# A two-layer decoder on eight cores: masks of neighbouring key tiles side by side, one batch's masks moved off TensorE, and a new order of the mixers

## The chip, the cores and the metric

One Trainium2 chip, eight cores, one batch of the output per core. Every core runs the same program without talking to the others. The metric is the device time of the slowest core in microseconds. A core has TensorE (PE; its weight loads are PEld), VectorE (DVE), ScalarE (ACT), GpSimd (POOL) and SyncE (SP, which here only issues transfers).

## The reference, cut to what matters

`x` is (8, 256, 128). Two layers, each a mixer, a cross attention and a feed-forward, with a residual and a layer norm behind each:

```python
x = ln(x + mlstm(x))                       # "a" in the kernel: 8 heads, gated, decaying memory
x = ln(x + attention(x, ctx, mask))        # "b": 16 heads of 8, keys masked by mask[q, k]
x = ln(x + soft_moe(x))                    # "c": dispatch = softmax over the BATCH axis
x = ln(x + wide_attention(x))              # "d": 16 heads, values of 64
x = ln(x + attention(x, ctx, causal))      # "e": 16 heads of 8, causal
x = ln(x + ffn(x))                         # "f"

score = where(mask == 0, -inf, q @ k.T / sqrt(8));  weights = softmax(score)
logits = einsum('bmd,dnp->bmnp', x, phi);  dispatch = softmax(logits, axis=0)
combine = softmax(logits over all 64*32 slots of one token)
```

The softmax over the batch axis is why each core computes a and b for all eight batches, its own first, and from c on only its own batch.

## The kernel before, in words

Seven stages follow one another; between stages all engines meet at a barrier. The **mixers** (a and b, about 305 us), the **MoE** (c), the two attentions d and e, and the ffn.

**Mixers.** One list of operations, `MixerOrder.work`, is made once: each operation such as `b.key2` has a number in `STARTS`, each batch an offset in `PACE` (for a and for b), and the list is sorted by their sum. Each engine walks that list and issues its own part of every operation in that order, so it is the queue order of PE, DVE, ACT, POOL and SP at once; an engine that waits holds up all that stands behind it. Small PSUM results go through a ring of four banks (`take`, `fill`, in list order), the big score tiles through two pairs of banks (`pair_use`).

- a: `a.gates` (SP, line 833) loads 1 MB of gate maxima into one of three tiles W; `a.causal` (POOL, 931) adds the causal term; `a.decay` (ACT, 1013) takes exponentials; `a.scores0` to `2` (PE 1249, DVE 1105 and 1117) multiply scores in; `a.outputs` (PE 1264, ACT 1021) and `a.by_token` (PE 1273, DVE from 1126) and `a.head_norm` (POOL 950, DVE 1141, 1146) finish the heads, `a.result` and `a.apply` the norm. Before the scores, `a.store` writes split parts of q and k to DRAM (839) and `a.load` reads them back stacked, in eight transfers (640). `g.x` (SP, 825) loads 1 MB of x, which `a.result` needs first.
- b: `b.max0` to `7` compute masked row maxima: PE writes scores of 48 rows in two halves of the array into two banks (line 1330), then either PE adds the mask, one 512-column product of the identity with `maskq` for each bank (1337), and DVE takes one maximum for each bank (1175), or DVE adds the mask and takes the maximum in one custom instruction for each 256 columns (1179). `masked_by_tensor` chooses the first for batches below `TENSOR_MASKS`. The maxima go back as an extra row of q (`b.max_row`, `b.mrow`). `b.key0` to `3` compute the scores again by key, two key tiles each: four products of 49 rows (1362), then two mask products of 128 rows (1365); ACT exponentiates (1068), `b.values` multiplies by the values (1378, in four 32-column groups of the array), and `b.by_token`, `b.turn_out`, `b.output` finish.

**MoE's end.** PE's loop over 32 units writes logits (428), waits for DVE's maximum over the batches (366), subtracts it (437), ACT exponentiates (320). POOL sums over the batches, DVE inverts and scales (350); `slots_of` (448) waits for `weights_done`. After the loop: `less_max(31)`, then for q = 0 to 3 `logits_by_slot(q)` (482: logits for the combine weights; 485: minus the token's own maximum, which waits for `less_top_done` of DVE, 373), with `experts` (459) and `slots_of` in between, then `combine` (498). POOL builds the `stacks` that d needs (1549, 1555) as soon as its own last sum is done. PE ends the stage with `wait_picks` and sixteen filler products (`stay_busy`, 1591).

**e.** For each of four groups and two query tiles: scores (1987), causal mask (1994), DVE maximum (1880); later the same by key (2035 and the mask behind it).

Of the kernel before, what the change touches and what calls it, by code (L numbers as in the profile page):

```python
# [26 lines left out]
B, S, D = 8, 256, 128  # L27
P = 128
# [167 lines left out]
def moe(nc, x_all, w, held, stacks):  # L196
# [11 lines left out]
    with ExitStack() as outer:  # L208
# [7 lines left out]
        with ExitStack() as ctx:  # L216
# [38 lines left out]
            with nc.Block() as block:  # L255
# [12 lines left out]
                def _(pool):  # L268
# [5 lines left out]
                    for u in range(UNITS - 2):  # L274
# [133 lines left out]
                def _(pe):  # L408
# [63 lines left out]
                    less_max(UNITS - 1)  # L472

                    def logits_by_slot(q):
# [41 lines left out]
                    mm = combine(range(8, CH))  # L516
# [6 lines left out]
class Gates:  # L523
# [111 lines left out]
def stack_rows(sp, dst, half, parts, windows, landed):  # L635

    (slot, _), (row, _), (_, n) = parts.ap
    for i, (first, step) in enumerate(windows):
# [3 lines left out]
            .then_inc(landed, 16)  # L642


TENSOR_MASKS = 4


def masked_by_tensor(b, n):
# [1659 lines left out]
```

## Time and profile before

| | us |
|---|---|
| three runs | 525.25, 526.1, 562.35 |
| median | 526.1 |
| profiled execution, its own time | 527.55 |
| its span on the slowest core (core 3) | 525.7 |
| spans of the eight cores | 516.6 to 525.7 |

Busy share of the span on core 3: PE 80%, PEld 47%, DVE 65%, ACT 48%, POOL 39%. A stage has its own limit, so these shares say little about any one stage. A busy PE is a modelled time (matmuls overlap); the distance from the start of one group of matmuls to the start of the next is what a group costs PE while it runs without a pause. The time around the span is 527.55 - 525.7 = 1.85 us.

### The profile page before, as it was taken

The numbers are of one execution on the slowest core, as the hardware profiler recorded it, in microseconds if no ns is written. First come the engines' busy times: TensorE is split into PE (matmuls) and PEld (weight loads), VectorE is DVE, ScalarE is ACT, GpSimd is POOL, SyncE is SP. The second block draws the span as 40 slices with busy tenths as digits, with TensorE's granted clock in tenths as the row PEclk, the third lists the DMA queues.
The fourth block names the chain that finished last, engine by engine and source line by source line (L and its number), as shares of the span: only waits on it lengthen the run. The fifth ranks groups of instructions, "written<-read, shape, count | busy, mean of one in ns | idle before, by whom it ended". The sixth has DMA issues, their size and how long they took to land. (4 is left out here: it accounts for less than half of the span.)

```text
span 525.7 us, 10146 instructions; the slowest of 8 cores (516.6 to 525.7 us)
## 1 busy us (share of the span) xinstructions
PE 421.5 (80%) x3564; PEld 249.0 (47%) x3564; DVE 340.6 (65%) x902; ACT 252.6 (48%) x494; POOL 206.8 (39%) x252
## 2 busy tenths in 40 slices
PE   4504666668799999999999679999999988978871
PEld 2302344424244344444334379888876744554341
DVE  0302677889988675877784329999998249454622
ACT  0108676775665566667656424434443045502420
POOL 3026876795305020221111109999998050000000
PEclk9756567878799999999999969999998989998997
DMA  7395764664620312222300064111110000100000
GB/s 163 92 241 145 203 172 131 183 159 138 213 62 11 91 42 62 75 69 63 101 2 2 2 188 126 42 61 41 57 47 22 0 12 0 48 1 1 2 2 11
DMA packets 37389, 40.51 MB, mean 77 GB/s; under 512 B 4082, under 2 KB 30690, under 8 KB 36954
## 3 DMA queue, kind: packets, MB, share of 16 engines
q1 hardware_dynamic: 36538, 37.59, 26.6%
q10 hardware_dynamic: 800, 2.26, 1.2%
q8 instruction: 29, 0.48, 0.4%
q14 instruction: 22, 0.18, 0.1%
HBM read 33.08 MB, written 6.68 MB: 76 GB/s over the span
## 5 line engine op out<-in xcount | busy, mean ns | idle before, releaser
L1068 ACT ACTIVATE m_E<-m_Sc 128x1024 f32<-128x1024 f32 x64 | 62.1, 1023 | 22.9 <-PE m_Sc L1365 22.7
L428 PEld LDWEIGHTS c_L<-held_c_phi,c_xT 128*128 128x128 f32 x512 | 62.1, 195 | 2.4
L428 PE MATMUL c_L<-held_c_phi,c_xT 128*128 128x128 f32 x512 | 63.2, 278 | 0.0
L320 ACT ACTIVATE c_E<-c_L 128x1024 f32<-128x1024 f32 x32 | 32.8, 1024 | 50.2 <-PE c_L L437 48.2
L1179 DVE CUSTOM_DVE_ANT_0 m_masked_out<-m_ring,m_maskq 128x256 bf16<-128x256 f32 x128 | 45.9, 421 | 13.6 <-PE m_ring L1330 13.6
L1175 DVE TENSOR_REDUCE m_mx<-m_ring 128x2 f32<-128x512 f32 x64 | 40.8, 683 | 14.0 <-PE m_ring L1337 13.1
L1013 ACT ACTIVATE m_W<-m_W,m_bs 128x128 f32<-128x128 f32 (+1 forms) x128 | 45.8, 444 | 0.0
L366 DVE TENSOR_REDUCE c_M<-c_L 128x128 bf16<-128x1024 f32 x32 | 37.6, 1175 | 8.5 <-PE c_L L428 8.4
L278 POOL TENSOR_TENSOR c_half_sum<-c_E 128x512 f32<-128x512 f32 x30 | 38.0, 1268 | 12.0 <-ACT c_E L320 9.8
L931 POOL TENSOR_TENSOR m_W<-m_W,m_future 128x1024 f32<-128x1024 f32 x16 | 37.6, 2361 | 12.0 <-DMA m_W<-gates_g_dram 12.0
L1105 DVE SCALAR_TENSOR_TENSOR m_W<-m_Sc,m_W 128x1024 f32<-128x1024 f32 x16 | 19.6, 1223 | 31.5 <-PE m_Sc L1249 30.2
L1365 PE MATMUL m_Sc<-m_maskk,held_identb 128*128 128x512 bf16 x128 | 38.8, 384 | 0.0
L1378 PE MATMUL m_ring<-m_E,m_bV 128*32 128x256 f32 x512 | 34.0, 385 | 0.6 <-issue 0.2
L1330 PE MATMUL m_ring<-m_bk,m_bq 48*128 48x256 bf16 x256 | 25.2, 280 | 9.0 <-DVE m_mx L1175 5.9
L345 DVE RECIPROCAL c_Rz<-c_Zs 128x128 f32<-128x128 f32 x32 | 30.1, 941 | 0.0
L1249 PE MATMUL m_Sc<-m_aq,m_ak 48*128 48x128 bf16 (+1 forms) x128 | 11.5, 302 | 22.8 <-issue 22.8
L915 POOL TENSOR_TENSOR m_zu<-m_z,m_bparts 128x512 f32<-128x512 f32 x8 | 9.2, 1156 | 50.1 <-ACT m_bparts L1040 50.1
L1362 PE MATMUL m_Sc<-m_bq,m_bk 49*128 49x256 bf16 x256 | 25.1, 274 | 0.3 <-ACT m_E L1068 0.3
L1264 PE MATMUL m_ring<-m_W,m_aV 128*32 128x256 f32 (+1 forms) x256 | 15.9, 403 | 10.0 <-DVE m_W L1117 10.0
L1330 PEld LDWEIGHTS m_ring<-m_bk,m_bq 48*128 48x128 bf16 x256 | 8.1, 95 | 31.9 <-issue 22.6
L279 POOL TENSOR_TENSOR c_half_sum<-c_half_sum 128x256 f32<-128x256 f32 x30 | 21.9, 729 | 2.4
L959 POOL TENSOR_TENSOR m_xres<-x_all,held_b_bo 128x256 f32<-128x256 f32 x8 | 5.8, 725 | 41.0 <-DVE mb_ve L168 41.0
(322 smaller groups left out, 858.8 us busy)
## 6 DMA issues: line engine op xcount, KB each, us to landing
m_W<-gates_g_dram SPq DMA_DIRECT2D x8, 1024.0 KB, 7.8
m_b_parts<-m_bparts SPq DMA_DIRECT2D x16, 256.0 KB, 3.7
c_We<-in_c_W SPq DMA_DIRECT2D x16, 256.0 KB, 2.6
m_bq<-m_b_parts SPq DMA_DIRECT2D x32, 96.0 KB
m_bk<-m_b_parts SPq DMA_DIRECT2D x32, 96.0 KB
m_a_parts<-m_aparts SPq DMA_DIRECT2D x32, 64.0 KB, 2.2
m_aq<-m_a_parts SPq DMA_DIRECT2D x32, 48.0 KB
m_ak<-m_a_parts SPq DMA_DIRECT2D x32, 48.0 KB
```

Of the source, the lines that this page charges most:

```text
L278: ch.link(pool.tensor_tensor(half_sum[:], e[:, 0:4], e[:, 4:8], ALU.add))
L320: act.activation(E[:, u % KEPT], L[:, u % RING], ACT.Exp).then_inc(exp_done, 1)
L366: dve.tensor_reduce(M[:, u % RING], L[:, u % RING].rearrange("p b n -> p n b"), AX.X, ALU.max)
L428: mm = pe.matmul(L[:, u % RING, b, :], xT[:, b, tt * P:(tt + 1) * P], phi[:, c * P:(c + 1) * P], start=b % 4 == 0, stop=True, skip_group_c ...
L931: pool.tensor_tensor(W[b % NW][:, :, dst], W[b % NW][:, :, src], future[:, :].unsqueeze(1).broadcast_to([P, NH, P]), ALU.add)\
L1013: ins = act.activation(W[b % NW][:, h, cols], W[b % NW][:, h, cols], ACT.Exp, bias=bs[:, b % 2, kt, h:h + 1], scale=-1.0)
L1068: act.activation(E[:, (2 * g + kt) % 4, :, :], Sc[:, i, :].rearrange("p (j q) -> p j q", j=GJ), ACT.Exp, scale=SCALE).then_inc(pair_free[i ...
L1175: dve.tensor_reduce(mx[:, qt, col:col + 2], src.rearrange("p (c k) -> p c k", c=2), AX.X, ALU.max).then_inc(done, 1)
L1179: ins = dve.tensor_tensor_reduce(masked_out[:, i, c, :], src[:, c * S:c * S + S], maskq[:, qt, :], 1.0, -BIG, ALU.add, ALU.max, accum_out= ...
L1330: mm = pe.matmul(dst[:, c * S:(c + 1) * S], q[rows, 2 * g + c, qt * P:(qt + 1) * P], k[rows, 2 * g + c, :], start=c == 0, stop=not by_tens ...
L1365: mm = pe.matmul(Sc[:, i, 512 * half:512 * half + 512], identb[:, :], maskk[:, kt].rearrange("p c q -> p (c q)"), start=False, stop=True, ...
L1378: mm = pe.matmul(dst[32 * j:32 * j + 32, 0:S], bV[b % NB][:, kt, GJ * g + j, :], E[:, (2 * g + kt) % 4, j, :], start=kt == 0, stop=kt == 1 ...
```

## The change

Five edits.

1. `TENSOR_MASKS` goes from 4 to 3: the maxima of batch 3 are masked on DVE.
2. In `b.key`, the mask of key tile 1 is written first (with `start=True`) and its scores are added to it, so that the masks of key tiles 0 and 1 stand next to each other in PE's queue. The same for odd `b.max` of the batches that PE masks, and for query tile 1 and key tile 1 in e.
3. `STARTS` and `PACE` are replaced, and with them the order of all five queues in the mixers. In SP's queue `g.x` moves from behind `g.store` to behind `a.load` of batch 0 (past `a.gates` of batches 0 and 1, `a.store` and `a.load` of batch 0), and `b.store` of batch 0 goes ahead of `a.load` of batch 4. In DVE's queue `a.by_token` of each batch now stands behind that batch's own three `a.scores` (from batch 1 on with `a.result` of the batch before in between); before, the next batch's first scores stood ahead of it.
4. In the MoE, the four products of `logits_by_slot(0)` go ahead of `less_max(31)`; the part that needs `less_top_done` stays behind it.
5. In the MoE, POOL waits for all 32 `weights_done` of DVE before it builds the stacks.

```diff
@@ moe, gpsimd
+                    pool.wait_ge(weights_done, UNITS)
                     stacks.build(pool, 0)
@@ moe, tensor
-                    less_max(UNITS - 1)
-                    def logits_by_slot(q):
+                    def logits_by_slot(q, less=True):
...
+                        if less:
+                            less_top_of(q)
+                    def less_top_of(q):
                         for half in range(2):
...
+                    logits_by_slot(0, less=False)
+                    less_max(UNITS - 1)
                     pe.wait_ge(onesb_done, 1)
                     pe.wait_ge(less_top_done, TT)
-                    logits_by_slot(0)
+                    less_top_of(0)
                     logits_by_slot(1)
@@ the order
-    "g.masks0": 0, "g.project0": 113.7, "g.scan0": 198.6, "a.qk0": 644.9, "a.split1": 698.4, "a.split0": 724.8,
-    "a.split2": 734.9, "g.turn0": 812.1, "a.causal0": 812.1, "g.store0": 870.2, "a.causal1": 882.6, "a.decay0": 902.9,
-    "a.decay1": 949.2, "a.decay2": 975.3, "a.scores0": 991.4, "a.scores1": 1001.4, "g.x0": 1020.1,
-    "a.values0": 1023.8, "a.scores2": 1076.2, "a.outputs0": 1140.5, "a.by_token0": 1196.8, "a.scale0": 1204.4,
-    "a.head_norm0": 1279.8, "a.turn0": 1356.7, "a.gates0": 1392.4, "a.result0": 1433.2, "b.k0": 1443.6,
...
+    "g.masks0": 0, "g.project0": 1122.6, "g.scan0": 1332.5, "a.split0": 1506.3, "a.qk0": 1512, "a.split2": 1527.8,
+    "a.split1": 1534.6, "g.turn0": 1537.6, "a.causal0": 1648.5, "a.causal1": 1651.8, "a.decay0": 1708.8,
+    "a.decay1": 1712.1, "a.scores0": 1772.6, "a.decay2": 1781.6, "a.scores1": 1789.5, "a.values0": 1806.9,
+    "a.scores2": 1807.9, "g.store0": 1814.1, "a.scale0": 1845.2, "a.outputs0": 1847.9, "a.by_token0": 1871.2,
+    "a.head_norm0": 1919.3, "a.turn0": 1960.5, "a.gates0": 1975.8, "a.result0": 1996.5, "a.store0": 2087.1,
+    "b.x_turn0": 2088.7, "a.apply0": 2094.8, "a.load0": 2161.9, "b.k0": 2164.3, "b.q0": 2187.5, "b.split0": 2211.2,
+    "b.split1": 2225, "g.x0": 2238.4, "b.split2": 2276.5, "b.max0": 2483.5, "b.max1": 2498, "g.context0": 2501.1,
+    "b.max2": 2533.3, "b.max3": 2556, "b.max4": 2581.3, "b.max5": 2623.5, "b.value0": 2652.1, "b.max6": 2663.3,
+    "b.max7": 2682.8, "b.max_row0": 2715.2, "b.store0": 2789.4, "b.key0": 2841.2, "b.key1": 2869.8,
...
-PACE = {"a": (0, 194.9, 366.8, 545.7, 747.3, 1018.4, 1182, 1358.6),
-        "b": (0, 306.4, 665.3, 1007.5, 1357.8, 1706.1, 2055.1, 2406.3), "g": (0,)}
+PACE = {"a": (0, 177.2, 324.2, 481.6, 636.7, 796.4, 945.1, 1103),
+        "b": (0, 265.2, 531.4, 792.8, 1052.8, 1319.5, 1576.2, 1845.3), "g": (0,)}
-TENSOR_MASKS = 4
+TENSOR_MASKS = 3
@@ mixers, tensor, by_key (b.max, and e's two loops, in the same way)
+                        mask_first = kt == 1
+                        def mask():
+                            for half in range(2):
+                                mm = pe.matmul(Sc[:, i, 512 * half:512 * half + 512], identb[:, :],
+                                               maskk[:, kt].rearrange("p c q -> p (c q)"), start=mask_first,
+                                               stop=not mask_first, skip_group_check=True)
+                            return mm
+                        if mask_first:
+                            mask()
                         for c in range(2):
                             for half in range(2):
...
+                                               q[rows, 2 * g + c, :], start=c == 0 and not mask_first,
+                                               stop=c == 1 and mask_first, skip_group_check=True)
+                        if not mask_first:
+                            mm = mask()
                         mm.then_inc(pair_full[i], 1)
```

## Rows read from the trace of the kernel before

**Rows 1.** The head of the page: span and instructions.
```profile
span 525.7 us, 10146 instructions; the slowest of 8 cores (516.6 to 525.7 us)
```

**Rows 2.** Busy time by stretch: length, each engine's busy us, clock, DMA.
```profile
44.50:106.16 61.66, 41.80 (x324) 25.42 (x324) 44.31 (x107) 44.73 (x128) 45.92 (x46) 0.72 0.64 171
106.16:150.00 43.84, 33.69 (x246) 15.21 (x246) 39.92 (x90) 27.32 (x76) 24.30 (x26) 0.81 0.58 165
...
187.35:208.74 21.39, 21.39 (x189) 8.43 (x186) 13.22 (x30) 12.74 (x22) 3.65 (x4) 1.00 0.23 63
208.74:226.98 18.24, 17.44 (x175) 7.92 (x172) 13.89 (x75) 13.05 (x24) 3.65 (x4) 1.00 0.28 75
```

**Rows 3.** Waits of PE from 150 to 299: us in total, times, longest.
```profile
PE m_ring L1397 <- DVE m_mx L1179: 2.2, 3, 0.7
...
PE m_ring L1378 <- issue: 0.2, 1, 0.2
```

**Rows 4.** Page's groups of DVE: count, busy us, mean ns, idle before.
```profile
L1179 DVE CUSTOM_DVE_ANT_0 m_masked_out<-m_ring,m_maskq 128x256 bf16<-128x256 f32 x128 | 45.9, 421 | 13.6 <-PE m_ring L1330 13.6
L1175 DVE TENSOR_REDUCE m_mx<-m_ring 128x2 f32<-128x512 f32 x64 | 40.8, 683 | 14.0 <-PE m_ring L1337 13.1
```

**Rows 5.** Timeline of PE at 238: start, length, line, tiles, count.
```profile
237.84 0.40 PE L1330 MATMUL m_ring<-m_bk,m_bq 48*128 48x256 bf16 x4
238.05 0.40 PE L1362 MATMUL m_Sc<-m_bq,m_bk 49*128 49x256 bf16 x4
238.38 0.60 PE L1365 MATMUL m_Sc<-m_maskk,held_identb 128*128 128x512 bf16 x2
238.92 0.39 PE L1362 MATMUL m_Sc<-m_bq,m_bk 49*128 49x256 bf16 x4
```

**Rows 6.** Timeline of PE at 159.
```profile
159.14 0.61 PE L1337 MATMUL m_ring<-m_maskq,held_identb 128*128 128x512 bf16 x2
159.58 0.38 PE L1282 MATMUL m_ring<-held_ident,x_all 128*128 128x128 f32 x2
```

**Rows 7.** Timeline of SP and POOL, 23 to 41; the page's W loads.
```profile
23.05 0.56 SPq L825 DMA_DIRECT2D x_all<-in_x  x1
24.81 0.39 SPq L833 DMA_DIRECT2D m_W<-gates_g_dram  x1
36.79 1.55 SPq L640 DMA_DIRECT2D m_aq<-m_a_parts  x2
35.96 4.64 POOL L931 TENSOR_TENSOR m_W<-m_W,m_future 128x1024 f32<-128x1024 f32 x2 [9.41 <-DMA m_W<-gates_g_dram]
m_W<-gates_g_dram SPq DMA_DIRECT2D x8, 1024.0 KB, 7.8
```

**Rows 8.** Timeline of PE, DVE and POOL at the MoE's end.
```profile
394.23 0.60 PE L437 MATMUL c_L<-c_M,c_minus 128*128 128x512 bf16 x2 [1.23 <-DVE c_pm L367]
395.52 3.22 PE L482 MATMUL c_L<-c_xT,held_c_phi 128*128 128x256 f32 x8 [0.69 <-issue]
399.38 1.95 PE L482 MATMUL c_L<-c_xT,held_c_phi 128*128 128x256 f32 x8
408.37 0.71 PE L448 MATMUL c_ST<-c_E,x_all 128*128 128x128 f32 x4
416.61 3.62 PE L1591 MATMUL c_L<-stacks_pick,held_identb 128*128 128x512 bf16 x16
404.69 0.58 DVE L350 TENSOR_TENSOR c_E<-c_E,c_Rz 128x128 f32<-128x128 f32 x1
395.68 2.65 POOL L1549 MEMSET stacks_pick<- 128x3072 bf16 x1
405.51 0.18 POOL L1560 TENSOR_TENSOR stacks_ones<-held_ident 128x1 f32<-128x1 f32 x1
```

**Rows 9.** Timeline of PE and ACT at 50: outputs of batch 0.
```profile
49.94 1.51 PE L1264 MATMUL m_ring<-m_W,m_aV 128*32 128x256 f32 x32 [1.39 <-DVE m_W L1117]
51.51 0.60 ACT L1021 ACTIVATE m_aOs<-m_ring 128x512 f32<-128x512 f32 x1 [0.26 <-PE m_ring L1264]
```

More of the change, by code:

```diff
@@ L1326, in maxima, with mask @@
                     banks = [fill(pe, f"b.max{n}", b, f".{half}") for half in range(2)]
+                    mask_first = by_tensor and n % 2 == 1
+                    mask_last = by_tensor and not mask_first
+                    def mask(dst):
+                        return pe.matmul(dst, identb[:, :], maskq[:, qt].unsqueeze(1).broadcast_to([P, 2, S]),
+                                         start=mask_first, stop=mask_last, skip_group_check=True)
+                    if mask_first:
+                        for dst, _ in banks:
+                            mask(dst)
                     for c in range(2):
@@ L1357, in by_key @@
                         pe.wait_ge(pair_free[i], use)
+                        mask_first = kt == 1
[5 more added lines that the diff above has]
+                            return mm
+                        if mask_first:
+                            mask()
                         for c in range(2):
@@ L1982, in _, with mask @@
                         pe.wait_ge(v_read, 2)
+                    mask_first = causal and qt == 1
+                    mask_last = causal and not mask_first
+                    def mask():
+                        for half in range(2):
+                            dst = Sc[:, u % 2, 512 * half:512 * half + 2 * keys].rearrange("p (c k) -> p c k", c=2)
+                            mm = pe.matmul(dst[:, :, keys - P:keys], identb[:, :], held["causal_q"][:, qt],
+                                           start=mask_first, stop=mask_last, skip_group_check=True)
+                        return mm
+                    if mask_first:
+                        mask()
                     for c in range(2):
@@ L1987, in _ @@
                             mm = pe.matmul(Sc[:, u % 2, at:at + keys], qst[rows, 2 * g + c, qt * P:(qt + 1) * P],
-                                           kst[rows, 2 * g + c, 0:keys], start=c == 0, stop=not causal and c == 1,
-                                           skip_group_check=True)
-                    if causal:
-                        for half in range(2):
-                            dst = Sc[:, u % 2, 512 * half:512 * half + 2 * keys].rearrange("p (c k) -> p c k", c=2)
-                            mm = pe.matmul(dst[:, :, keys - P:keys], identb[:, :], held["causal_q"][:, qt],
-                                           start=False, stop=True, skip_group_check=True)
+                                           kst[rows, 2 * g + c, 0:keys], start=c == 0 and not mask_first,
+                                           stop=not mask_last and c == 1, skip_group_check=True)
+                    if mask_last:
+                        mm = mask()
                     mm.then_inc(max_full, 1)
@@ L2030, in by_key, with mask @@
                         nq = P if short else S
+                        mask_first = causal and kt == 1
+                        mask_last = causal and not mask_first
+                        def mask():
+                            for half in range(2):
+                                dst = Sc[:, kt, 512 * half:512 * half + 2 * nq].rearrange("p (n q) -> p n q", n=2)
+                                mm = pe.matmul(dst[:, :, 0:P], identb[:, :], held["causal_k"][:, kt],
+                                               start=mask_first, stop=mask_last, skip_group_check=True)
+                            return mm
+                        if mask_first:
+                            mask()
                         for c in range(2):
@@ L2035, in by_key @@
                                 mm = pe.matmul(Sc[:, kt, at:at + nq], kst[rows, 2 * g + c, kt * P:(kt + 1) * P],
-                                               qst[rows, 2 * g + c, S - nq:S], start=c == 0,
-                                               stop=not causal and c == 1, skip_group_check=True)
-                        if causal:
-                            for half in range(2):
-                                dst = Sc[:, kt, 512 * half:512 * half + 2 * nq].rearrange("p (n q) -> p n q", n=2)
-                                mm = pe.matmul(dst[:, :, 0:P], identb[:, :], held["causal_k"][:, kt], start=False,
-                                               stop=True, skip_group_check=True)
+                                               qst[rows, 2 * g + c, S - nq:S], start=c == 0 and not mask_first,
+                                               stop=not mask_last and c == 1, skip_group_check=True)
+                        if mask_last:
+                            mm = mask()
                         mm.then_inc(scores, 1)
```

20 lines of the change are left out of this document (7 added, 13 removed), and 10 rows, old and new, of the table STARTS.

## The prediction

> **What bounds the kernel now.** I read the head of the page first: the span is 525.7 us [rows 1], so the profiled execution's 527.55 us have 1.85 us around it. Then the busy time by stretch: the mixers fill 305 us, and they have two regimes. From 44 to 106 no engine is full (DVE 44.31 of 61.66 us, POOL 45.92), and from 106 to 150 DVE is (39.92 of 43.84) [rows 2]. From 150 to 299 the maxima, keys and values of batch after batch run, and there PE sets the pace. The list of PE's waits shows it best: seven rows, from 2.2 down to 0.2 us, add up to 6.6 us in 149 [rows 3]. DVE in turn has waited 13.6 and 14.0 us ahead of the two kinds of maxima [rows 4]. A reader should see in the two last rows of the stretches that one batch of b takes 18.24 us where DVE masks the maxima ahead, and 21.39 where PE does, with DVE at 13 to 14 us in both [rows 2].
>
> **The change, part by part.** The sum is made against the profiled execution, 527.55 us; the median of the three runs, 526.1, is 1.45 us lower, and I carry the difference over to it.
>
> *Masks side by side.* The price is read from starts, since PE's busy times overlap. Four products of 48 rows followed by four of 49 take 0.21 us to the next start; the same four followed by 128-row masks take 0.33; two masks followed by 49-row products take 0.54 [rows 5], and followed by 128-row work 0.44 [rows 6]. So each change between half-array and whole-array work costs 0.10 to 0.12 us. I sorted both lists by start plus pace and counted the changes in PE's queue (48 or 49 rows, 128 rows, 32 columns as three kinds): from the first `b.key` on, 241 before and 183 after; 8 more vanish earlier, where DVE is the bound, and count nothing. 58 x 0.10 = 5.8 us off. Bounds: 0 if PE stops being the bound, 58 x 0.12 = 7.0.
>
> *Batch 3's masks.* Sixteen mask products leave PE at 0.44 / 2 = 0.22 us each [rows 6]: 3.5 us off; the difference of the two stretches, 21.39 - 18.24 = 3.2, agrees [rows 2]. DVE gets 32 custom instructions at 45.9 / 128 = 0.36 for 16 maxima at 40.8 / 64 = 0.64 [rows 4]: 11.5 - 10.2 = 1.3 us more. DVE has room, but only four ring banks lie between the engines and PE already waits for DVE's maxima before a transpose [rows 3]; I charge all 1.3 us. Bounds of the two edits' PE part together: 0 and 10.5 off.
>
> *The new order, start.* The 1 MB of x goes behind batch 0's stack in SP's queue. Before, x is issued at 23.05 and the first W at 24.81, and POOL gets W at 35.96, 11.15 us later; the median of eight W loads is 7.8 [rows 7]. That gives 3.4 us; if x took half of the 11.15, 5.6. The loads of batch 0's stack, issued from 36.79 [rows 7], were behind the same two megabytes. x now stands ahead of `a.store` and `a.load` of batch 1, so what batch 0 gains batch 1 can give back: the lower bound is 0. I take 4.0, between the two readings. x itself is covered: its first reader, `a.result` of batch 0, stands in DVE's queue behind batch 1's scores, whose stack is issued after x. If that cover failed, DVE would wait a load's 7.8 us once.
>
> *The new order, a.* All five queues move in the stretch where nothing is full. DVE's 17.4 us of idle from 44 to 106 [rows 2] can shrink or grow. `b.store` of batch 0 is now ahead of `a.load` of batch 4 on SP, so a late split holds up batch 4's scores, and `a.scale` and `a.head_norm` hold POOL's `a.causal` of a later batch in the same way as before. No row prices this. I take 0, between 5 off and 5 on: a third of that idle.
>
> *MoE's end.* Now `less_max(31)` waits 1.23 us, and the eight passes of `logits_by_slot(0)` follow 0.69 us after it and take 3.22 us, against 1.95 for the same eight at 399.38 [rows 8]. After the change they run in that gap, and PE comes earlier to `slots_of(15)`, at 408.37 before. That needs DVE's last weights, which end at 404.69 + 0.58 = 405.27 [rows 8]: at most 3.1 us off. What follows it up to the end of `combine`, 416.61 - 408.37, stays, so the output is ready near 413.5. But POOL starts the stacks at 405.27 instead of 395.68 and needs 405.51 - 395.68 = 9.8 us, to 415.1; `wait_picks` holds PE until then, and the sixteen fillers take 3.62 [rows 8]: 418.7 against 416.61 + 3.62 = 420.2. So 1.5 us off, and what is late next is POOL. Bounds 0 and 3.1.
>
> *e.* By key, each of four groups loses one change, 0.4 us at most; I count 0.2, with bounds 0 and 0.4.
>
> Sum: -5.8 - 3.5 + 1.3 - 4.0 + 0 - 1.5 - 0.2 = -13.7 us. 527.55 becomes 513.85, and the median 526.1 becomes **512.4 us**. A difference of 2%, 10.5 us, is about what a measurement of this kernel can tell from no change.
>
> **Rivals.**
>
> *DVE is the bound of the b part.* In the 18.24 us of a batch PE's weight loads are busy 7.92 us, 43%, and DVE 13.89, 76% [rows 2]. If DVE with its four banks sets the pace, the PE work taken away returns nothing, and batch 3 costs 1.3: -4.0 + 1.3 - 1.5 - 0.2 = -4.4, 521.7 us. Against it speak DVE's 27.6 us of waits for PE and PE's 6.6 [rows 3, 4]; for it, that DVE would fill 84% of a batch shortened to 16.5. Chance 0.13. The Trainium skill (Perfetto Trace Analysis, "Identifying the Most-Contended Engine") says that the busy share of matmuls misjudges how near TensorE is to its limit, that the share of weight loads is to be read, and that the engine with the highest occupancy comes first. By that rule this rival would be the forecast; the waits in this trace say otherwise.
>
> *The masks do not come to stand together.* Key tile 1's mask must wait until ACT has freed its pair of banks; if PE waits between the two masks, the saved change is lost: 13.7 - 5.8 = 7.9 off, 518.2 us. Against it: no row among PE's waits from 150 on names ACT's exponentials [rows 3]. Chance 0.05.
>
> *DVE waits for its own chain in a; this is the slower one.* `a.by_token` now stands right behind its own batch's scores, so DVE waits until PE has made the outputs (1.51 us), ACT has copied them (0.60) [rows 9] and PE has turned them (four like the two that take 0.38 [rows 6], some 0.6): 2.7 us for each batch, and up to twice that at the lower of PE's two clocks, 1.2 GHz (the mean share granted from 44 to 106 is 0.72 [rows 2]). Before, the next batch's scores filled this. Eight batches: 22 to 43 us, in the middle 33, on top of the rest: 526.1 - 13.7 + 33 = 545 us. It decides from 24 us of new idle on, 3.0 for every batch. Against it: DVE idles 17.4 us in that stretch already [rows 2], and in the new list from batch 4 on maxima of b stand between scores and `a.by_token`. Chance 0.09. In the milder form only four batches pay, 4 x 3.8 = 15 us: 527.6 us, chance 0.12.
>
> **How the numbers follow.** The forecast has 0.61; its own range is 503 to 519, from its terms' bounds less the unlikely case that all go one way. The range to hold 8 in 10 reaches over the first two rivals: **503 to 524**. Faster by over 2% (below 515.6): most of the forecast's own range, 0.57. Within 2%: the rest of it with the rivals at 518.2, 521.7 and 527.6, 0.33. Slower: the third rival's full form with a little more for an order that misfits elsewhere, 0.10.
>
> **What would show it.** Masks: in PE's timeline a group of keys reads four, four masks, four, with 0.33, about 0.86 and 0.22 to 0.33 us from start to start, and a batch of b takes about 16.6 us in the stretches, with DVE's waits ahead of the maxima smaller. If PE's waits from 150 on grow beyond 12 us on DVE's maxima, the first rival holds. Start: POOL's first W about 32, DVE's first scores of a about 41. If DVE's first `a.by_token` of batches 0 to 3 show waits on PE over 3 us each and the first `b.max` comes later than 106, the third holds. MoE: no wait of 1.23 us between the last two subtractions, fillers ending 1.5 us earlier after the stage's start, with PE waiting for POOL's picks. The forecast is wrong if the mixers' end doesn't come at least 8 us earlier.

## The result, and the profile after

The changed kernel takes 537.4 us (median of four runs, 535.0 to 539.1), the kernel before 528.2 beside it: a ratio of 1.016, with a 95% interval of 1.011 to 1.021. The forecast was 512.4 with a range of 503 to 524, so the time went the other way, by 9 us, and 25 us from the forecast. (Ratios leave out the disturbed runs that medians still hold, so the two can differ a little.)

The head of the page answers [rows 1]:

```profile
span 533.2 us, 10163 instructions; the slowest of 8 cores (522.4 to 533.2 us)
```

To see where the time went I took the same marks on all eight cores of each kernel's profiled execution and averaged the stretches between them, which removes most of the scatter of one core's start. The marks: **first scores** is DVE's first `scores` instruction (`m_W<-m_Sc,m_W`); **first row** and **last row** are ACT's copies of the row of maxima of batch 0 and 7 (`m_nmT<-m_ring`); **MoE** is its first matmul; **d done** is PE's first transpose of stage e; **end** is the core's span.

```
us, mean of 8 cores   to first   to first  to last  to MoE  to d    to end   end
                      scores     row       row              done
before                43.7       87.8      148.2    24.2    166.1   52.2     522.3
changed               41.7      102.0      137.5    25.5    166.7   53.3     526.7
difference            -2.0      +14.2      -10.7    +1.3    +0.6    +1.1     +4.4
```

The mean of the cores rises by 4.4 us, and the metric, which takes the slowest core, by twice that: the slowest core stands 6.5 us above the mean after (533.2 against 526.7) and 3.4 us before. The other three runs after have such a distance too, 5.5 to 9.8 us. Why the cores spread more is open; the account below is of the mean.

So the part that the prediction worked out in detail, the steady part from the first to the last row of maxima, gained even more than forecast (10.7 us against 5.8 + 3.5 - 1.3 = 8.0, though by other shares, as the last part shows). All of it and more is lost before, in the stretch where the first mixers run, to which the prediction gave 0. The stretches of one core (core 2, the slowest after the change) show the same; columns as in [rows 2]. Before, from the first batch's scores to the fifth's:

```profile
45.45:93.19 47.74, 31.27 (x249) 19.21 (x246) 34.87 (x78) 34.16 (x98) 34.60 (x34) 0.71 0.66 172
```

After:

```profile
43.52:107.33 63.81, 37.39 (x264) 22.00 (x260) 45.52 (x98) 36.14 (x100) 37.04 (x40) 0.63 0.50 150
...
202.12:219.18 17.06, 16.77 (x174) 8.23 (x170) 14.83 (x77) 12.85 (x24) 3.66 (x4) 1.00 0.29 80
219.18:236.33 17.15, 16.86 (x178) 8.30 (x172) 14.83 (x77) 12.85 (x24) 3.66 (x4) 1.00 0.28 78
```

The first line is the same stretch; the two others are batches 2 and 3 of the second mixers, 17.06 and 17.15 us where [rows 2] have 21.39 and 18.24.

What became longer shows when DVE's groups from 38 to 175 us are set side by side (line, tiles, shapes, count | busy us, mean ns | idle before). After:

```profile
L1111 DVE SCALAR_TENSOR_TENSOR m_W<-m_Sc,m_W 128x1024 f32<-128x1024 f32 x16 | 19.5, 1217 | 18.3 <-PE m_Sc L1255 17.6 <-DVE m_W L1111 0.7
...
L1152 DVE SCALAR_TENSOR_TENSOR m_ahn<-m_ahn,mh_rstd,m_lnbs 128x128 f32<-128x128 f32 x14 | 16.9, 1250 | 1.4 <-POOL mh_rstd L956 1.3
L173 DVE TENSOR_SCALAR x_all<-ma_r,ma_mv,ma_rstd 128x128 f32<-128x128 f32 x12 | 12.1, 1049 | 0.6
...
L1147 DVE SCALAR_TENSOR_TENSOR m_ahn<-mh_r,mh_mv,m_lnws 128x128 f32<-128x128 f32 x14 | 4.2, 344 | 0.0
```

Before, the same core and stretch:

```profile
L1141 DVE SCALAR_TENSOR_TENSOR m_ahn<-mh_r,mh_mv,m_lnws 128x128 f32<-128x128 f32 x16 | 10.0, 665 | 0.6 <-DVE m_W L1117 0.5 <-DVE m_W L1105 0.2
L1146 DVE SCALAR_TENSOR_TENSOR m_ahn<-m_ahn,mh_rstd,m_lnbs 128x128 f32<-128x128 f32 x16 | 6.7, 462 | 0.3
L173 DVE TENSOR_SCALAR x_all<-ma_r,ma_mv,ma_rstd 128x128 f32<-128x128 f32 x12 | 5.8, 526 | 0.0
```

The instructions are the same ones, on the same shapes (14 of 16 were recorded after the change). The second step of `head_norm` (L1146, now L1152) went from 462 to 1250 ns, the apply of the norm (L173) from 526 to 1049, while the first step (L1141, now L1147) fell from 665 to 344. An instruction of fixed size with a changing mean is being held by something. The timelines of DVE and POOL at 53 us say by what:

```profile
53.37 0.61 DVE L1147 SCALAR_TENSOR_TENSOR m_ahn<-mh_r,mh_mv,m_lnws 128x128 f32<-128x128 f32 x2
54.40 4.83 DVE L1152 SCALAR_TENSOR_TENSOR m_ahn<-m_ahn,mh_rstd,m_lnbs 128x128 f32<-128x128 f32 x2 [0.43 <-POOL mh_rstd L956]
59.16 1.21 DVE L1111 SCALAR_TENSOR_TENSOR m_W<-m_Sc,m_W 128x1024 f32<-128x1024 f32 x1
...
53.54 0.75 POOL L956 TENSOR_TENSOR mh_rstd<-mh_ve,mh_half 128x2 f32<-128x2 f32 x1 [1.52 <-DVE mh_ve L168]
54.25 0.19 POOL L934 COPY m_bs<-gates_bT 128x16 f32<-128x16 f32 x1
54.40 4.69 POOL L937 TENSOR_TENSOR m_W<-m_W,m_future 128x1024 f32<-128x1024 f32 x2
```

POOL takes the square root for the norm, and its next work in the new list is the causal addition of the batch two ahead: two instructions of 128x1024, 2.35 us each. The root releases DVE's second step at the same moment, and DVE's two instructions, 0.35 us each when alone, last as long as POOL's two (4.83 and 4.69 us). They are not idle time: no list of waits shows them, only their duration does. While they stand, the next batch's scores stand behind them.

### The profile page after: what moved, and what is told of

It reads as the page before. It is cut to its first block and busy times, and to the rows that moved or that the text cites. A ratio compares the mean times of both kernels' runs of the same rounds, so it can differ in the third digit from the quotient of the medians.

```text
span 533.2 us, 10163 instructions; the slowest of 8 cores (522.4 to 533.2 us)
## 1 busy us (share of the span) xinstructions
PE 419.6 (79%) x3548; PEld 253.5 (48%) x3548; DVE 356.3 (67%) x950; ACT 252.4 (47%) x494; POOL 207.1 (39%) x252
## 5 line engine op out<-in xcount | busy, mean ns | idle before, releaser
L1185 DVE CUSTOM_DVE_ANT_0 m_masked_out<-m_ring,m_maskq 128x256 bf16<-128x256 f32 x160 | 57.3, 419 | 9.3 <-PE m_ring L1346 9.3
L937 POOL TENSOR_TENSOR m_W<-m_W,m_future 128x1024 f32<-128x1024 f32 x16 | 37.3, 2353 | 3.9 <-DMA m_W<-gates_g_dram 3.9
L1181 DVE TENSOR_REDUCE m_mx<-m_ring 128x2 f32<-128x512 f32 x48 | 30.7, 683 | 9.0 <-PE m_ring L1346 5.8
L1377 PE MATMUL m_Sc<-m_maskk,held_identb 128*128 128x512 bf16 x128 | 33.3, 382 | 0.0
L907 POOL TENSOR_TENSOR m_azu<-m_az,m_aparts 128x256 f32<-128x256 f32 x8 | 5.4, 670 | 42.5 <-issue 42.5
L1255 PEld LDWEIGHTS m_Sc<-m_aq,m_ak 48*128 48x128 bf16 x128 | 5.5, 115 | 32.0 <-issue 27.9
```

The lines of the kernel that those rows point to most:

```text
L937: pool.tensor_tensor(W[b % NW][:, :, dst], W[b % NW][:, :, src], future[:, :].unsqueeze(1).broadcast_to([P, NH, P]), ALU.add)\
L1181: dve.tensor_reduce(mx[:, qt, col:col + 2], src.rearrange("p (c k) -> p c k", c=2), AX.X, ALU.max).then_inc(done, 1)
L1185: ins = dve.tensor_tensor_reduce(masked_out[:, i, c, :], src[:, c * S:c * S + S], maskq[:, qt, :], 1.0, -BIG, ALU.add, ALU.max, accum_out= ...
L1377: mm = pe.matmul(Sc[:, i, 512 * half:512 * half + 512], identb[:, :], maskk[:, kt].rearrange("p c q -> p (c q)"), start=mask_first, stop=n ...
```

## The experiments

Two theories. **Theory 1:** the new order puts DVE's head norm and norm apply under POOL's causal additions, and DVE stands still for a whole POOL instruction each time. **Theory 2,** the prediction's third rival: DVE waits for its own products, since `a.by_token` stands right behind its batch's scores. The table of all runs comes behind the texts.

**The order, alone and left out.** *x1* is the changed kernel with STARTS and PACE of before; *x2* is the kernel before with the new STARTS and PACE.

> The changed kernel with the order of before (its list of starts and paces): the masks side by side, three batches masked by TensorE and the MoE's end stay. If the new order is what cost the time, this is about 10 us faster than the kernel before: near 517 to 519 us, with the stretch from the first batch's scores to the fifth's back at 48 us (64 in the changed kernel) and the part from the first row of maxima to the last still 8 to 9 us shorter than before. If the masks or the MoE's end cost it, this stays above the kernel before, 530 us or more.

> The kernel before with the new list of starts and paces alone. If the order is the cause: slower than the changed kernel, 543 to 549 us, since it pays the 16 us between the first and the fifth batch's scores and has none of the gain of the masks. If the order is innocent and another edit costs the time: at or below the 528 us of before.

Measured: x1 521.3 us, ratio to before 0.988 (0.980 to 0.996); x2 541.3 us, 1.025 (1.017 to 1.032). First scores to first row 87.6 and 101.7 us. The order costs the 14 us, whatever else is changed, and the other edits gain with either order. x1 was expected at 517 to 519 and gained less; x2 came out just under its 543 to 549.

**POOL's additions in smaller pieces,** the new order kept: quarters (*x3*), later halves (*w4*) and eighths (*z4*):

```
-  pool.tensor_tensor(W[b % NW][:, :, dst], W[b % NW][:, :, src], future...broadcast_to([P, NH, P]), ALU.add)
+  for h in range(0, NH, 2):          # 4: halves, 1: eighths
+      ins = pool.tensor_tensor(W[b % NW][:, h:h + 2, dst], W[b % NW][:, h:h + 2, src], ..., ALU.add)
+  ins.then_inc(arg_done, 1)          # as before, once for the whole addition
```

> The changed kernel, with each of POOL's 16 additions of the causal mask made by four instructions of two heads (128x256 each) instead of one of 128x1024. Theory 1, that VectorE's instructions with operands in SBUF stand still for as long as one such POOL instruction runs: the second step of the head norm (mean 1250 ns) and the apply of the norm (mean 1049 ns) fall back towards 500 ns, some 10 to 16 us less busy time on DVE, and the run gains 6 to 14 us: 523 to 531. Theory 2, that VectorE waits for its own chain of products, since by_token stands right behind its own batch's scores: the stretch from first to fifth scores stays at 60 us or more, and the run at 535 us or more.

> The changed kernel with each causal addition made by two instructions of four heads (128x512). If VectorE's step waits out one POOL instruction: its mean under one is about 1.3 us (2450 ns under a whole addition, 832 under a quarter, 560 under an eighth), and the run lies between the changed kernel's 537 and the quarters' 517, near 522 to 528. If only the total of POOL's time counted, it would be 537 or more.

> The changed kernel, with each causal addition made by eight instructions of one head (128x128). If the 6.7 us that the quarters left (first to fifth scores 53.8 us against 47.1 before) are still VectorE standing under POOL's instructions: the head norm's second step, 832 ns under a quarter, falls to about 550 and the stretch to 50 us, if POOL's larger total does not hold up the scores. If they are VectorE's wait for its own products: the stretch stays at 53 us or more, and the run at 517 to 521.

Measured: halves 522.5 us, 0.988 (0.979 to 0.997); quarters 517.2, 0.981 (0.974 to 0.988); eighths 518.6, 0.981 (0.975 to 0.988). The quarters came out better than the 523 to 531 expected, the halves as expected. DVE's second step at the same place, with POOL's additions that start at the same moment (those that start before 60 us are counted), here in halves:

```profile
56.90 2.67 DVE L1153 SCALAR_TENSOR_TENSOR m_ahn<-m_ahn,mh_rstd,m_lnbs 128x128 f32<-128x128 f32 x2 [0.42 <-POOL mh_rstd L957]
56.90 3.81 POOL L938 TENSOR_TENSOR m_W<-m_W,m_future 128x512 f32<-128x512 f32 x3
```

The same two timelines in quarters:

```profile
54.24 1.60 DVE L1153 SCALAR_TENSOR_TENSOR m_ahn<-m_ahn,mh_rstd,m_lnbs 128x128 f32<-128x128 f32 x2 [0.42 <-POOL mh_rstd L957]
54.24 5.61 POOL L938 TENSOR_TENSOR m_W<-m_W,m_future 128x256 f32<-128x256 f32 x8
```

And in eighths:

```profile
54.93 1.06 DVE L1153 SCALAR_TENSOR_TENSOR m_ahn<-m_ahn,mh_rstd,m_lnbs 128x128 f32<-128x128 f32 x2 [0.42 <-POOL mh_rstd L957]
54.93 5.50 POOL L938 TENSOR_TENSOR m_W<-m_W,m_future 128x128 f32<-128x128 f32 x13
```

Over the eight cores, 48 such steps overlap an addition in each of the four kernels. With POOL's instruction at 2357, 1277, 729 and 457 ns, the step takes 2441, 1355, 818 and 551 ns, always POOL's duration and 78 to 94 ns; with POOL idle it takes 349 in all four. From first scores to first row the kernels need 102.0, 94.9, 91.2 and 89.2 us, and 87.8 before. POOL's total grows (37.3 us busy in 16 instructions, 44.4 in 64), and the kernel becomes faster: what counts is the length of one instruction. Theory 1 holds.

Theory 2 is not out. DVE's busy and idle time from first scores to first row, mean of the cores, parts the two:

```
us                     before  changed  halves  quarters  eighths
DVE busy               68.6    78.6     71.2    67.3      63.5
DVE idle               19.2    23.3     23.7    23.9      25.7
  for its own products 1.6     11.6     10.7    9.3       10.1
  for the next scores  9.9     1.8      1.8     1.8       1.8
```

Of the 14 us some 10 are longer instructions and some 4 idle time. In that idle time the waits for DVE's own products rise by 10 us, as Theory 2 has it, while the waits for the next scores fall by 8. Smaller pieces leave both where they are. So the 1.4 us that the eighths keep is a balance, DVE busy 5.1 us less than before and idle 6.5 more, and not the price of the waits. The test set down for the eighths went the way of Theory 2: from the first batch's scores to the fifth's they take 53.3 us (47.1 before, 63.8 changed, 53.8 in quarters), and the run lies in the 517 to 521 set down for it. That stretch alone is no fair measure, since the new order puts more into it: each batch's `a.by_token` ahead of the next batch's scores. One thing beside the two theories is open: TensorE's mean granted clock, made up of its two levels, 1.2 and 2.4 GHz, falls from 0.77 to 0.68 of full speed in this stretch (0.74 with eighths), where PE is busy 62% of the time against 68% before. How much of the waits for products comes from that was not tried alone.

**POOL's order alone.** *x7* moves only `a.causal` in the new list, ahead of the square root (starts 1590 and 1594); *z3* does that with quarters; *y2* is the kernel before, in which POOL alone walks the new list.

> The changed kernel, in whose list of starts only a.causal is placed earlier, so that POOL adds the causal mask of batch b+2 ahead of the square root for batch b's head norm instead of right behind it. Theory 1: the collision with the head norm's second step is gone, its mean falls from 1250 ns to below 600, and the run gains 5 us or more if the root does not come later for it: 520 to 532. Theory 2 (VectorE waits for its own products): within 2 us of the changed kernel's 537.

> The changed kernel with both cures: the causal additions in four instructions each and, in POOL's list, ahead of the square root for the head norm. If what is left of the loss after the quarters (517 us) is collisions: faster still, 512 to 516. If it is VectorE's wait for its own products, or if the later root costs as much as the collisions left: 516 to 522.

> The kernel before, in which POOL alone goes by the new list and every other engine by the old one. Theory 1, if POOL's order by itself brings the additions over VectorE's steps: DVE's head norm and norm apply take 8 us or more of added time and the run is slower, 532 to 545 us. If it is VectorE's own order that makes it wait (theory 2): 525 to 530, as before.

Measured: x7 531.1 us, 1.006 (1.001 to 1.010); z3 540.6, 1.022 (1.016 to 1.029); y2 552.4, 1.044 (1.036 to 1.052). x7 lies in the 520 to 532 hoped for, but by luck: the second step is free (427 ns in the mean), yet the first step now stands under the additions (five of 16, at 2263 ns, on one core), and first scores to first row is 103.2 us, no less than in the changed kernel. What it gains lies elsewhere (table below), and I have no cause for it. With quarters, where 512 to 522 was expected, the same move is a loss of some 4% against quarters alone (1.022 and 0.981): the root stands behind the additions, and DVE waits for it. DVE's waits in z3 from 38 to 150 us (us in total, times, longest):

```profile
DVE m_ahn L1153 <- POOL mh_rstd L957: 14.8, 4, 4.8
...
DVE x_all L173 <- POOL ma_rstd L957: 5.5, 1, 5.5
```

y2 shows that POOL's list by itself is enough to bring the collision, into the step that DVE's old order has there (DVE's groups, 38 to 175 us):

```profile
L1162 DVE SCALAR_TENSOR_TENSOR m_ahn<-mh_r,mh_mv,m_lnws 128x128 f32<-128x128 f32 x12 | 15.1, 1301 | 0.6 <-DVE m_W L1138 0.5 <-DVE m_W L1126 0.2
L173 DVE TENSOR_SCALAR x_all<-ma_r,ma_mv,ma_rstd 128x128 f32<-128x128 f32 x10 | 11.4, 1184 | 0.0
```

Not all of y2's 24 us, more than the 532 to 545 expected, is collision: its first mixers lose 16 and its steady part 6 us. The other engines, left in the old order, then wait for POOL's new one; on core 2 from 100 to 190 us ACT waits 18.0 us in two times for POOL's causal additions. How the loss divides I did not work out. Moving work within a queue exchanges one hold for another; cutting the instruction removes it.

**Quarters in the order of before.** *x6* is the kernel before with quarters, *x5* the changed kernel with the order of before, x late, and quarters.

> The kernel before with POOL's causal additions in four instructions each, and nothing else. Theory 1: 2 to 5 us faster than before, by the same 5 to 6 us of DVE's head norm steps. Otherwise: the same within 1 us, or slower by the 7 us more that POOL is busy.

> The changed kernel with the order of before, x loaded behind batch 0's stack, and POOL's causal additions in four instructions each. In the order of before some of VectorE's head norms already stood under these additions (its first step took 665 ns in the mean, 345 in the changed kernel). Theory 1 (VectorE stands still under a POOL instruction with large operands in SBUF): these go down towards 345 and 460 ns, some 5 to 6 us of DVE's busy time, and as DVE is the bound only in a part of that stretch, 2 to 5 us are won: 517 to 520. If the gain of the quarters was something of the new order alone: the 522.6 us without them, or 2 us more, for POOL's additions take 44 us in place of 37.

Measured: x6 529.6 us, 1.002 (0.997 to 1.008); x5 521.0, 0.987 (0.977 to 0.996), against x4's 522.6. The expected 2 to 5 us can't be seen: x6 gains nothing, and the 1.6 us of x5 lie within the intervals. In the order of before the collisions are few (four first steps at 1460 ns on one core), and with quarters they become shorter but more: over all cores the first step goes from 617 to 511 ns in the mean and the second from 494 to 562, so that DVE's busy time from first scores to first row falls by 0.6 us only (68.6 to 68.0). So quarters are no gain in themselves; they mend the new order.

**The load of x.** *x4* is x1 with only `g.x` moved behind `a.load` of batch 0 (start 1735); *z5* is x3 with `g.x` moved back to the front (start 1815).

> The changed kernel with the order of before, in which only the load of x is moved behind the load of batch 0's stack, as in the new order. It parts the start from the rest of the order. If the start's gain is real and kept: 2 to 4 us less than the same kernel without the move, 514 to 517 us, with POOL's first causal addition near 32 us instead of 36. If batch 1 or a later load gives it back: the same time within 1 us.

> The changed kernel with quarters, in which only the load of x goes back ahead of batch 0's store and load. If the late x is what is left of the loss: first to second scores 13.4 us back to 9 to 10, first scores to first row of maxima 91.2 us to 87 to 88, first scores 1 to 2 us later, in all 1 to 3 us less than the kernel with quarters: 514 to 516. If it is VectorE's wait for its own products: first scores to first row stays at 90 to 91, and the run at 517 to 519.

Measured: x4 522.6 us, 0.993 (0.989 to 0.996); z5 519.3, 0.982 (0.973 to 0.991). x4 has its first scores 1.3 us sooner than x1 (41.4 against 42.7) and its second batch's scores 13.2 us behind them instead of 9.2: batch 1's stack is issued at 42.15 in x1 and at 46.27 in x4 (SP's timelines on core 2), behind x. In x1:

```profile
42.15 1.38 SPq L646 DMA_DIRECT2D m_aq<-m_a_parts  x2
```

In x4:

```profile
38.47 0.44 SPq L831 DMA_DIRECT2D x_all<-in_x  x1
...
46.27 1.38 SPq L646 DMA_DIRECT2D m_aq<-m_a_parts  x2
```

The first row comes at 132.6 us instead of 130.3 (mean of the cores): the gain is given back, and more in these traces, though the times can't be told apart. In the new order it does not matter where x stands: z5 needs 90.9 us from first scores to first row with 13.5 between the first two batches, as x3 does (91.2 and 13.4). That is what was set down for Theory 2, and the timeline of DVE on core 2 shows it at this place:

```profile
49.29 0.17 DVE L1133 TENSOR_TENSOR m_den<-m_ring,gates_emT 128x16 f32<-128x16 f32 x1 [3.73 <-PE m_ring L1280]
...
53.19 1.60 DVE L1153 SCALAR_TENSOR_TENSOR m_ahn<-m_ahn,mh_rstd,m_lnbs 128x128 f32<-128x128 f32 x2 [0.42 <-POOL mh_rstd L957]
54.71 1.21 DVE L1112 SCALAR_TENSOR_TENSOR m_W<-m_Sc,m_W 128x1024 f32<-128x1024 f32 x1
```

DVE waits 3.73 us for PE's outputs of batch 0, makes its head norm, and only then, without a pause, comes to the second batch's scores, which stand behind it in the new list.

**The other edits, each alone** on the kernel before: masks side by side in the mixers (*z6*), three batches masked by TensorE (*z7*, `TENSOR_MASKS = 3`), the MoE's end (*z8*).

> The kernel before with one edit: in the mixers' maxima and key tiles the masks of neighbouring tiles stand side by side (in the whole-chip order of before, four batches masked by TensorE). The prediction's term: 58 changes of mode at 0.10 us, 5.8 us off, 520 to 522 beside 526 to 528 of before; the part from the first row of maxima to the last shrinks by 5 to 6 us. If PE's starts hide part of the change of mode: 2 to 4 us off. If DVE sets that part: nothing.

> The kernel before with one edit: TensorE masks the maxima of three batches instead of four. The prediction's term: 3.5 us of PE off, 1.3 us of DVE on, 2.2 us off in all, 524 to 526 beside 526 to 528. If batch 3 still overlaps DVE's work of the first mixers: nothing or 1 us more.

> The kernel before with the edits at the MoE's end alone (the first logits before the last subtraction, POOL's stacks after the last weights). The prediction's term: 1.5 us off. By the runs so far: the MoE's output 1.0 to 1.4 us sooner after its start, 0.4 us lost until the next stage starts, and the next stage some 1 us longer, so nothing within 1 us in all.

Measured: 0.998 (0.995 to 1.001), 0.998 (0.994 to 1.002) and 1.000 (0.997 to 1.004): none can be told from no change by its time. The traces are sharper, since the steady part repeats to a few hundredths of a microsecond on every core. The stretches of batches 2 and 3 in z6:

```profile
190.86:211.44 20.58, 20.26 (x185) 9.16 (x186) 13.48 (x31) 13.01 (x23) 3.65 (x4) 1.00 0.23 65
211.44:229.15 17.71, 16.88 (x169) 8.16 (x170) 13.71 (x75) 12.70 (x24) 3.65 (x4) 1.00 0.28 77
```

And of batch 2 in z7:

```profile
185.54:203.85 18.31, 17.66 (x171) 7.57 (x170) 14.65 (x79) 12.92 (x24) 3.65 (x4) 1.00 0.26 74
```

Against [rows 2], the masks give 0.81 and 0.53 us in these two batches, 3.5 us from the third to the last row and 3.8 in the whole steady part; three batches give 3.1 in batch 2 and nothing in the batches behind it. z8 needs 0.3 us less from the MoE's start to the end of stage d, within what cores differ by.

**Halves of the order, and the MoE's end once more.** *w1* and *w3* are x3 in the order of before up to `a.apply` of batch 7 and up to `a.by_token` of batch 4, and in the new order behind it; *z2* is x3 with the MoE's end of before.

> The changed kernel with quarters, its work in the order of before up to the last batch of the first mixers (a.apply of batch 7) and in the new order behind it. If the new order's gain lies in the second mixers' steady part alone: first to fifth scores 46 to 50 us, third to last row of maxima 84.5 as in the changed kernel, 514 to 519 us. If the two halves of the order depend on each other: 520 or more.

> The changed kernel with quarters, in the order of before up to a.by_token of batch 4 and in the new one behind it. If what the quarters left is VectorE's wait for its own products in the first batches: first to fifth scores back at 46 to 49 us, DVE's waits ahead of by_token below 1 us, and the run 510 to 515. If it is the collision, which lies in the first batches as well: 48 to 54 us, as the order of before collides less, so this run parts the two only together with the eighths.

> The changed kernel with quarters and the MoE's end of the kernel before. If that end gave 1.5 us, as predicted: 518.7. By the run of that edit alone: 517.2 within 1 us, with the MoE's output 1.3 us later after its start and the next stage some 1 us shorter.

Measured: w1 522.9 us, 0.989 (0.984 to 0.993); w3 524.4, 0.992 (0.989 to 0.996); z2 522.4, 0.988 (0.981 to 0.995). w1 has the short first stretch (87.3 us), but its steady part is 143.5 us and not 136, for the new list's gain there begins at batch 1 (its row to batch 2's: 24.8 us before, 22.1 in the new order, 26.0 in w1). w3 pays in the first stretch, 94.2 us, with 52.6 from first to fifth scores, where 46 to 49 would have spoken for Theory 2; as its order mixes both lists, it decides nothing. Both runs came out above what was hoped (514 to 519 and 510 to 515). The halves depend on each other. z2 came out higher than I expected and nearer to the prediction's 1.5 us, with 168.0 us from the MoE's start to the end of d against 166.0 in x3; with z8 showing 0.3, the worth of that edit stays open between 0 and 2 us.

```
us, mean of 8 cores   to first  to first  to last  to MoE  to d    to end   end
                      scores    row       row              done
x1 old order          42.7      87.6      141.7    24.2    166.3   52.4     514.9
x2 order alone        40.4     101.7      142.9    25.4    164.8   53.1     528.3
x3 quarters           40.9      91.2      136.0    25.7    166.0   52.3     512.1
x4 old order, x late  41.4      91.2      142.3    24.2    166.2   52.5     517.8
x5 x4 with quarters   40.4      90.8      141.2    24.1    165.9   52.4     514.8
x6 before, quarters   42.4      87.5      148.4    24.1    165.5   53.8     521.6
x7 causal ahead       39.9     103.2      136.4    25.4    166.8   52.7     524.4
y2 POOL's order       42.6     103.8      154.5    24.1    168.6   52.8     546.4
z3 x7 with quarters   40.4     107.3      139.0    25.4    166.9   53.7     532.7
z4 eighths            41.0      89.2      137.0    26.1    166.3   52.5     512.0
w4 halves             41.3      94.9      136.7    25.5    166.3   52.4     517.1
z5 x3, x early        42.7      90.9      135.9    25.6    166.1   52.2     513.4
z6 masks together     42.9      87.6      144.4    24.2    166.5   52.8     518.4
z7 three batches      43.2      86.9      145.4    24.2    167.8   53.7     521.1
z8 MoE's end          42.9      86.8      148.6    24.1    165.8   52.2     520.4
w1 seam at batch 7    42.7      87.3      143.5    25.4    166.6   53.1     518.5
w3 seam at batch 4    42.3      94.2      136.5    25.4    166.5   52.5     517.4
z2 x3, old MoE end    40.4      92.2      135.9    25.6    168.0   53.0     515.1
```

The quarters in the new order beat both kernels: 517.2 us, 1.9% less than before and, by the two ratios (0.981 / 1.016), 3.4% less than the changed kernel. Eighths and quarters with an early x are as good within their intervals.

## Why the prediction was wrong, point by point

*The new order, a: the step that failed.* The term was 0, "between 5 off and 5 on", with the remark that no row prices it. It measured +14.2 us to the first row of maxima, of which the eighths take back 12.8. The mechanism was not among the rivals: I looked for late data and waits, and the larger part of the price is a longer instruction. The trace of before held the price. Four of its first steps stand under a causal addition (on core 2), and one batch's two, on the page's core, read in the view of one tile

```profile
L1141 DVE SCALAR_TENSOR_TENSOR m_ahn<-mh_r,mh_mv,m_lnws x2: 351/1403/2455, 62.8 to 63.1; 128x128 f32<-128x128 f32 x2
```

(shortest/median/longest ns): 0.35 and 2.46 us for the same work. With the 2.36 us of POOL's addition [rows 7 have two in 4.64] it was to be seen what the order could do: in the new list of POOL the additions follow directly on the root that releases DVE's step. Six such steps at 2.10 us more and four or five applies at 1.4 us more come to some 19 us of DVE on each core. The order before had collisions too; what DVE's busy time rose by is 10.0 us.

The Trainium skill states a cause (Advanced Engine Details and Errata, "Mode Summary"): VectorE's second port to SBUF is shared with GpSimd, and GpSimd's instructions and VectorE's two-port ones block each other. The Trainium skill's GPSIMD Engine Reference ("Specifications") adds to VectorE's instructions in a two-port mode those with two SBUF inputs. The trace agrees: the steps with two SBUF operands are held, and so is the float32 apply (its held ones take 1774 ns in the mean, 342 with POOL idle), while the scores with an operand in PSUM stay at 1.22 us and the norm's statistics at 0.29 under the same additions. Whether the apply runs in a two-port mode no run shows. The halves, quarters and eighths show how long the hold lasts: as long as POOL's instruction.

*The third rival* (slower, 545 us, with a milder 527.6) had the right stretch and sign, and its mechanism is the smaller part. Its waits exist, as said; DVE's, from 44 to 106 us on core 2:

```profile
DVE m_W L1111 <- PE m_Sc L1255: 17.6, 2, 17.4
DVE m_den L1132 <- PE m_ring L1279: 7.1, 3, 3.0
DVE ma_r L1163 <- PE m_ring L1296: 3.9, 2, 3.1
```

Before, the same core and window:

```profile
DVE m_W L1105 <- PE m_Sc L1249: 28.8, 6, 20.9
```

The longest wait of either list for scores, 17.4 and 20.9 us, stands ahead of the first scores and belongs to the start. Without it this wait fell from 7.9 to 0.2 us: what the rival counted as new idle time is for the most part time that DVE had idled elsewhere before. The test that I named, waits over 3 us each and the first `b.max` after 106 us, came out half and half (3.0 at the longest, 115), and neither sign tells the waits from the longer instructions.

*Masks side by side, -5.8.* The price per change was right, the count was not the path's: from the third row on 0.53 to 0.81 us a batch against 58 / 8 x 0.10 = 0.73, but batches 0 to 2 overlap the first mixers, where PE is not the bound, so 3.8 us came. The group in PE's timeline has the forecast order, four, four masks, four, with 0.33, 0.97 and 0.23 us from start to start. I expected about 0.86 for the four masks; by my own price it should have been 4 x 0.22 and a change of 0.10, 0.98:

```profile
224.89 0.40 PE L1388 MATMUL m_Sc<-m_bq,m_bk 49*128 49x256 bf16 x4
225.22 1.04 PE L1377 MATMUL m_Sc<-m_maskk,held_identb 128*128 128x512 bf16 x4
226.19 0.39 PE L1388 MATMUL m_Sc<-m_bq,m_bk 49*128 49x256 bf16 x4
226.42 0.39 PE L1346 MATMUL m_ring<-m_bk,m_bq 48*128 48x256 bf16 x4
```

*Batch 3's masks, -3.5 + 1.3.* 3.1 us came, of the 3.5 of PE. So at most 0.4 of DVE's 1.3 was paid: it lay beside PE's work, where DVE had idle time [rows 4].

*DVE as the bound of b.* It fell: with the masks taken from PE the batches became shorter (z6, z7). In the changed kernel PE is busy 16.86 of the 17.15 us of batch 3 and DVE 14.83, and PE's waits on DVE's maxima from 150 to 299 us are 3.6 us, where over 12 would have spoken for this rival. The longest:

```profile
PE m_ring L1337 <- DVE m_mx L1181: 3.2, 1, 3.2
```

*Order in b, not in the sum.* The order alone (x2) takes 5.3 us off the steady part, which the sum did not hold; that the steady part gained more than forecast is owed to it, and so to luck. From the fourth to the last row 72.0 us before become 69.3 with the order alone (x2) and 67.4 with all edits; 1.3 us are returned behind the last row.

*Start, -4.0.* First scores come 2.0 us sooner, and x4 shows the prediction's lower bound at work: batch 1 pays it back.

*MoE's end, -1.5.* What is late next was named rightly: POOL builds its stacks from 410.92 to 420.78, the forecast 9.8 us, and PE's fillers wait for it (timelines of POOL and PE):

```profile
410.92 2.66 POOL L1574 MEMSET stacks_pick<- 128x3072 bf16 x1 [8.83 <-DVE c_E L351]
...
420.59 0.19 POOL L1585 TENSOR_TENSOR stacks_ones<-held_ident 128x1 f32<-128x1 f32 x1
...
420.77 3.61 PE L1616 MATMUL c_L<-stacks_pick,held_identb 128*128 128x512 bf16 x16 [0.26 <-POOL stacks_pick L1580]
425.76 0.41 PE L1956 MATMUL d_A<-held_ident,x_all 128*128 128x128 f32 x2 [1.38 <-PEq L72]
```

The output comes 0.9 us sooner after the MoE's start (109.5 to 108.6, mean of the cores), but stage d starts 0.4 us later behind it in every kernel with this edit, and d itself takes 52.4 to 53.0 us in all of them, 51.2 to 53.1 in the others, with a mean granted clock of 0.94 to 1.00 that follows this. The stretch from the MoE's start to the end of d is +0.6 in all. Why d's clock differs is open.

*e, -0.2.* Not to be seen: stage e to f took 36.1 us before and 36.6 after.

## What to carry to other kernels

When an order of work is changed, list for the moved instructions of VectorE and GpSimd which pairs come to run at the same time, and look in the old trace for one form whose duration varies between a short and a long value: that is the price of a collision, and it stands in no list of waits. A long GpSimd instruction with operands in SBUF is best cut into pieces before anything is reordered around it, since the hold was as long as one instruction here. The cut by itself gained nothing in the order of before (x6). And a gain counted per batch is to be counted only over the batches for which that engine sets the pace.

## What the runs showed of the hardware

A 128x128 float32 instruction of VectorE with two SBUF operands takes 0.35 us alone and 2.44, 1.36, 0.82 and 0.55 us beside a GpSimd addition of 2.36, 1.28, 0.73 and 0.46 us: it lasts 78 to 94 ns longer than the GpSimd instruction, which itself hardly grows (2.36 us beside a held step, 2.34 with VectorE idle). Under the same additions a VectorE instruction with an operand in PSUM (1.22 us) and the norm's statistics (0.29 us) keep their time. On TensorE, mask products of 128 rows between two groups of 49 rows cost a change on each side, 0.12 us ahead of them and 0.09 to 0.10 behind, whether two or four stand together (0.33 - 0.21; 0.54 - 0.44 and 0.97 - 4 x 0.22).
